# Packed first loads, and late K and Q weight blocks split on GpSimd, in a graph attention layer

### Which function is being tuned?

```python
# x: (128, 128, 512) float32, adj: (128, 128, 128) int32, 16 heads of 32
q, k, v = heads(x @ Wq + bq), heads(x @ Wk + bk), heads(x @ Wv + bv)
scores = einsum('bhqd,bhkd->bhqk', q, k) * 32 ** -0.5
scores = where(adj[:, None] == 0, -inf, scores)
out = einsum('bhqk,bhkd->bhqd', softmax(scores), v)
out = merge_heads(out) @ Wo + bo
return layernorm(x + out)        # over the last axis, no scale, no offset
```

### What was edited?

- The first K block, the first Q block and the first group of transposed x come in one DRAM tensor `early`, arranged by the host in four chunks; a chunk holds the 128 rows' worth of the K block, of the Q block and of x (128 x 768 values). Four loads replace four half-block loads and four x loads. One ScalarE and one VectorE instruction split the K and Q parts of a chunk together.
- `kq_hi` and `kq_lo` hold K and Q together; the staging places move, V's to `probsT`.
- TensorE makes six products per chunk, K and Q in turn; the two `keep_clock(1)` calls are gone, the warm-up of nine stays.
- The first four adjacency matrices come in one load (rows of 2 KB instead of 512 B); the bias load is issued by ScalarE.
- K and Q blocks 2 and 3 are split wholly by GpSimd (high and low part); before, ScalarE made the high parts and VectorE the low ones.
- The order on ScalarE and VectorE in units 0 and 1 changes: V's low parts stand between the masks of unit 0, and the turns of unit 0 between those of unit 1.

```diff
+    PAIR = 2 * P
+    STAGE = PAIR + TOK
...
+        kq_hi = sb("kq_hi", [P, 2, KC, D], F32R)
+        kq_lo = sb("kq_lo", [P, 2, KC, D], F32R)
+        vo_hi = [sb(f"w{w}_hi", [P, KC, D], F32R) for w in "vo"]
+        vo_lo = [sb(f"w{w}_lo", [P, KC, D], F32R) for w in "vo"]
...
-            if w < V and i < 2:
-                return probs[0][:, HC * (2 * i + w):HC * (2 * i + w + 1), :].rearrange("p h k -> p (h k)")
+                return probsT[:, HC * i:HC * (i + 1), :].rearrange("p h k -> p (h k)")
+            if w < V and i == 1:
+                return probs[w][:, 3 * HC:, :].rearrange("p h k -> p (h k)")
             if w < V:
                 return rows[:, GB, :] if (w, i) == (Q, 3) else v[:, GB + 2 * (i - 2) + w, :]
             return (rows[:, GB + 1, :], x_raw[:, 0, :], x_raw[:, 1, :], w_raw[:])[i]
 
-        def half_block(i):
-            return slice(i * D // 2, (i + 1) * D // 2)
+        def first_staged(c):
+
+            cells = probs[c // 2][:].rearrange("p h k -> p (h k)")
+            return cells[:, c % 2 * STAGE:(c % 2 + 1) * STAGE]
+
+        def pair_staged(c):
+
+            return first_staged(c)[:, :PAIR].rearrange("p (w m) -> p w m", w=2)
+
+        def pair_of(c):
+            return slice(P * c, P * (c + 1))
+
+        def hi_split(w, i):
+
+            return (late_hi_ready[w], i - 1) if w < V and i > 1 else (w_hi_ready[w], i + (w >= V))
+
+        def lo_split(w, i):
+            return (late_lo_ready[w], i - 1) if w < V and i > 1 else (w_lo_ready[w], i + (w >= V))
 
...
             if g == 0:
-                return probsT[:, HC * c:HC * (c + 1), :].rearrange("p h q -> p (h q)")
+                return first_staged(c)[:, PAIR:]
             return rows[:, c, :] if g == 1 else x_raw[:, c % 2, :]
...
+            def load_first(c):
+                sp.dma_start(first_staged(c), early[c]).then_inc(first_loaded[c], 16)
 
             def load_weight(w, dram, i):
                 sp.dma_start(w_staged(w, i), dram[i]).then_inc(w_loaded[w][i], 16)
 
             def load_adj(b):
-                upto(sp, mask_ready, b - GB + 1)
-                sp.dma_start(adj_in[:, b % GB, :], adj[b]).then_inc(adj_loaded[b % GB], 16)
+                sp.wait_ge(mask_ready, b - GB + 1)
+                sp.dma_start(adj_in[:, b % GB, :], adj[b // GB, :, b % GB, :]).then_inc(adj_loaded[b % GB], 16)
...
-            load_half(0, 0)
-            load_x(0, 0)
-            load_half(1, 0)
-            load_x(0, 1)
-            load_half(0, 1)
-            load_x(0, 2)
-            load_half(1, 1)
-            load_x(0, 3)
+            for c in range(KC):
+                load_first(c)
             load_weight(K, Wk, 1)
             load_weight(Q, Wq, 1)
-            sp.dma_start(bias_cols[:], bkqv).then_inc(biases_loaded, 16)
-            for b in range(GB):
-                load_adj(b)
+            sp.dma_start(adj_in[:], adj[0]).then_inc(first_adj_loaded, 16)
             for i in range(KC):
                 load_weight(V, Wv, i)
             load_weight(K, Wk, 2)
...
+            def w_high(w, i):
+                pool.wait_ge(w_loaded[w][i], 16)
+                nc.gpsimd.tensor_copy(w_hi(w, i), w_staged(w, i)).then_inc(late_hi_ready[w], 1)
+
             def w_low(w, i):
-                pool.wait_ge(w_hi_ready[w], i + 1)
-                nc.gpsimd.tensor_tensor(w_lo[w][:, i, :], w_staged(w, i), w_hi[w][:, i, :].bitcast(F32),
-                                        ALU.subtract).then_inc(w_lo_ready[w], 1)
+                pool.wait_ge(*hi_split(w, i))
+                nc.gpsimd.tensor_tensor(w_lo(w, i), w_staged(w, i), w_hi(w, i).bitcast(F32),
+                                        ALU.subtract).then_inc(lo_split(w, i)[0], 1)
...
             for b in range(GB):
                 mask(b)
+            w_high(K, 2)
+            w_low(K, 2)
+            w_high(Q, 2)
+            w_low(Q, 2)
             pool.wait_ge(cleared, 3)
-            for i in range(GB):
-                normalise(0, i)
+            normalise(0, 0)
+            normalise(0, 1)
+            w_high(K, 3)
+            w_low(K, 3)
+            normalise(0, 2)
+            normalise(0, 3)
             for u in range(1, LAST):
                 for g, c in splits_x(u - 1):
                     xT_low(g, c)
                 if u == 1:
+                    w_high(Q, 3)
+                    w_low(Q, 3)
                     mask(GB)
...
-            half_high(0, 0)
-            xT_high(0, 0)
-            half_high(1, 0)
-            xT_high(0, 1)
-            half_high(0, 1)
-            xT_high(0, 2)
-            half_high(1, 1)
-            xT_high(0, 3)
+            nc.scalar.dma_start(bias_cols[:], bkqv).then_inc(biases_loaded, 16)
+            for c in range(KC):
+                pair_high(c)
+                xT_high(0, c)
             w_high(K, 1)
-            w_high(Q, 1)
             act.wait_ge(biases_loaded, 16)
             k_out(0)
             act.wait_ge(bias_ready, 1)
             q_out(0)
+            w_high(Q, 1)
+            k_out(1)
             w_high(V, 0)
-            k_out(1)
             w_high(V, 1)
             w_high(V, 2)
             w_high(V, 3)
-            w_high(K, 2)
-            w_high(Q, 2)
-            w_high(K, 3)
+            exps(0, 0)
             q_out(1)
-            exps(0, 0)
             exps(0, 1)
             evict_v(0, A)
             exps(0, 2)
             exps(0, 3)
-            w_high(Q, 3)
             evict_v(0, B)
+            exps(1, 0)
+            k_out(2)
             xT_high(1, 0)
-            k_out(2)
-            exps(1, 0)
             exps(1, 1)
...
+            def pair_low(c):
+                dve.wait_ge(pair_hi_ready, c + 1)
+                nc.vector.tensor_tensor(kq_lo[:, :, 0, pair_of(c)], pair_staged(c),
+                                        kq_hi[:, :, 0, pair_of(c)].bitcast(F32),
+                                        ALU.subtract).then_inc(pair_lo_ready, 1)
...
-                if (u, i) == (0, 0):
-                    dve.wait_ge(w_lo_ready[K], 2)
-                    dve.wait_ge(w_lo_ready[Q], 2)
-                if (u, i) == (1, 0):
-                    dve.wait_ge(w_lo_ready[V], KC)
+                if u < 2 and i == 0:
+                    dve.wait_ge(pair_lo_ready, KC)
+                    dve.wait_ge(xT_lo_first, KC)
+                    dve.wait_ge(w_lo_ready[(K, Q)[u]], 1)
...
-            half_low(0, 0)
-            xT_low(0, 0)
-            half_low(1, 0)
-            xT_low(0, 1)
-            half_low(0, 1)
-            xT_low(0, 2)
-            half_low(1, 1)
-            xT_low(0, 3)
+            for c in range(KC):
+                pair_low(c)
+                xT_low(0, c)
             w_low(K, 1)
-            w_low(Q, 1)
             dve.wait_ge(biases_loaded, 16)
             nc.vector.tensor_scalar(scaled_bias[:], bias_cols[:, KC:2 * KC], SCALE, None,
                                     ALU.mult).then_inc(bias_ready, 1)
-            for i in range(KC):
-                w_low(V, i)
-            for i in range(GB):
-                masked_scores(0, i)
-                maxima(0, i)
-            w_low(K, 2)
+            w_low(Q, 1)
+            w_low(V, 0)
+            w_low(V, 1)
+            masked_scores(0, 0)
+            maxima(0, 0)
+            w_low(V, 2)
+            masked_scores(0, 1)
+            maxima(0, 1)
+            w_low(V, 3)
+            masked_scores(0, 2)
+            maxima(0, 2)
+            masked_scores(0, 3)
+            maxima(0, 3)
             inverse_sums(0, 0)
             inverse_sums(0, 1)
-            w_low(Q, 2)
             masked_scores(1, 0)
             maxima(1, 0)
+            inverse_sums(0, 2)
             turn(0, 0)
-            inverse_sums(0, 2)
-            w_low(K, 3)
-            turn(0, 1)
-            inverse_sums(0, 3)
-            turn(0, 2)
             masked_scores(1, 1)
             maxima(1, 1)
-            turn(0, 3)
+            inverse_sums(0, 3)
+            turn(0, 1)
             masked_scores(1, 2)
             maxima(1, 2)
-            w_low(Q, 3)
-            inverse_sums(1, 0)
+            turn(0, 2)
             masked_scores(1, 3)
             maxima(1, 3)
+            inverse_sums(1, 0)
+            turn(0, 3)
             xT_low(1, 0)
-            xT_low(1, 1)
             inverse_sums(1, 1)
...
+            def first_products(c):
+                banks = (kq_bank, oy_bank)
+                pe.wait_ge(pair_hi_ready, c + 1)
                 pe.wait_ge(xT_hi_ready, c + 1)
-                nc.tensor.matmul(qk_bank(m, w)[:], w_hi[w][:, m, P * c:P * (c + 1)], xT_hi[0][:, c, :],
-                                 start=(c == 0), stop=False)
-
-            def low_products(n, c):
-                w, m = FIRST[n]
-                pe.wait_ge(*((half_lo[n], 1) if c < KC // 2 else (w_lo_ready[w], m + 1)))
+                for w in (K, Q):
+                    nc.tensor.matmul(banks[w][:], kq_hi[:, w, 0, pair_of(c)], xT_hi[0][:, c, :],
```

(140 more changed lines are left out.)

4 lines of the change are left out of this document (removed).

### What did one profiled run look like?

The page is one execution under the profiler, slowest core; times in us unless marked ns, Lnnn a source line. Parts: engine busy times, 40 slices in busy tenths (PEclk is TensorE's granted clock), DMA queues, the critical chain, the costliest instruction groups (busy, mean ns, idle before and its releaser), DMA issues. The chain is left out here.

```text
span 232.0 us, 5372 instructions; the slowest of 8 cores (230.1 to 232.0 us)
## 1 busy us (share of the span) xinstructions
PE 221.1 (95%) x1826; PEld 176.3 (76%) x1826; DVE 184.9 (80%) x353; ACT 163.2 (70%) x622; POOL 129.4 (56%) x152
## 2 busy tenths in 40 slices
PE   7799999999999999999999999999999999999980
PEld 7478767787788878788787878788787878876760
DVE  1528899988797979998795949999695959988882
ACT  4545999996979885839296784829387583938732
POOL 1050353758556769776547358665437246598632
PEclk9999999999999999999999999999999999999997
DMA  5999625089846665676655534364355724334524
GB/s 100 290 319 330 183 62 128 16 209 248 259 100 193 130 161 123 202 188 166 158 142 132 130 81 102 93 162 112 94 135 135 223 54 93 90 89 141 136 90 181
DMA packets 29978, 34.69 MB, mean 150 GB/s; under 512 B 3456, under 2 KB 21888, under 8 KB 29952
## 3 DMA queue, kind: packets, MB, share of 16 engines
q1 hardware_dynamic: 29664, 33.84, 55.4%
q10 hardware_dynamic: 288, 0.52, 0.6%
HBM read 13.90 MB, written 4.19 MB: 78 GB/s over the span
## 5 line engine op out<-in xcount | busy, mean ns | idle before, releaser
L416 POOL TENSOR_TENSOR probs<-probs,inv_sum 128x512 f32<-128x512 f32 x62 | 65.6, 1062 | 79.4 <-DVE inv_sum L736 79.1
L575 ACT ACTIVATE probs<-probs,neg_max 128x128 f32<-128x128 f32 x256 | 99.2, 395 | 7.6 <-DVE neg_max L724 7.6
L575 ACT ACTIVATION_READ_ACCUMULATOR probs<-probs,neg_max 128x1 f32 x256 | 49.7, 194 | 0.0
L743 DVE STREAM_TRANSPOSE turned_probs<-probs 128x512 f32<-128x512 f32 x62 | 42.9, 693 | 3.6 <-POOL probs L416 2.7
L724 DVE TENSOR_REDUCE neg_max<-probs 128x4 f32<-128x512 f32 x64 | 43.9, 685 | 2.1
L716 DVE TENSOR_TENSOR probs<-scores,mask_add 128x512 f32<-128x512 f32 x64 | 42.9, 672 | 0.6 <-PE scores L1002 0.6
L542 ACT ACTIVATE k_all<-kq_bank,bias_cols 128x512 f32<-128x512 f32 (+1 forms) x15 | 10.1, 675 | 31.4 <-PE kq_bank L923 30.3
L923 PE MATMUL pT_bank<-wv_hi,xT_hi 128*128 128x512 f32 x64 | 25.4, 397 | 0.0
L923 PE MATMUL pT_bank<-wv_lo,xT_hi 128*128 128x512 f32 x64 | 25.0, 391 | 0.0
L923 PE MATMUL pT_bank<-wv_hi,xT_lo 128*128 128x512 f32 x64 | 24.9, 389 | 0.0
L923 PE MATMUL kq_bank<-xT_hi,wk_hi 128*128 128x512 f32 x56 | 23.2, 414 | 0.0
(11 more groups left out here) (142 smaller groups left out, 430.3 us busy)
## 6 DMA issues: line engine op xcount, KB each, us to landing
probsT<-turned_probs SPq DMA_DIRECT2D x124, 128.0 KB, 2.7
rows<-x SPq DMA_DIRECT2D x16, 256.0 KB, 3.9
result<-rows SPq DMA_DIRECT2D x14, 256.0 KB, 2.1
x_raw<-xT SPq DMA_DIRECT2D x8, 256.0 KB, 3.3
probsT<-xT SPq DMA_DIRECT2D x4, 256.0 KB, 5.7
adj_in<-adj SPq DMA_DIRECT2D x16, 64.0 KB, 5.3
probs<-Wv SPq DMA_DIRECT2D x4, 256.0 KB, 8.7
rows<-xT SPq DMA_DIRECT2D x4, 256.0 KB, 10.6
```

The lines of the kernel that those rows point to most:

```text
L416: nc.gpsimd.tensor_tensor(probs[two][:, heads(i), :], probs[two][:, heads(i), :], inv_sum[:, two, heads(i)].unsqueeze(2).broadcast_to([P, ...
L575: last = nc.scalar.activation(probs[two][:, h, :], probs[two][:, h, :], ACT.Exp, bias=neg_max[:, two, h:h + 1], accum_out=exp_sum[:, two, ...
L743: nc.vector.transpose(turned_probs[:, half, :, i % 2, :, :].rearrange("p b j c -> p j b c"), probs[u % 2][:, heads(i), :].rearrange("p j ( ...
```

### What were the times without the change?

| | |
|---|---|
| time, median of 3 runs | 234.08 us (233.64, 234.08, 236.16) |
| span of the profiled execution (its own time is one of such runs) | 232.0 us; the eight cores 230.1 to 232.0 us |
| granted TensorE clock, mean of core 4 (the one profiled) | 0.995 |
| busy: PE (matmul) | 221.1 us, 95% of the span |
| busy: VectorE (DVE) | 184.9 us, 80% |
| busy: ScalarE (ACT) | 163.2 us, 70% |
| busy: GpSimd (POOL) | 129.4 us, 56% |
| DMA: share of 16 engines' span in queue 1 | 55.4%; 79.8% in the first 30 us |

### What was predicted before the run?

TensorE was taken to bound the kernel nearly everywhere, with loads setting the pace in the opening. Gains of 1.8 us there and 0.5 us in units 1 and 2 gave 234.1 to 231.8 us, 8 in 10 between 229.9 and 234.0.

### Did it help?

Run time went up by 0.81%.

The kernel became slower: 236.64 us median against 234.04 us, ratio 1.0081 with a 95% interval of 1.0052 to 1.011, about 1.9 us. The forecast was 231.8 us. In some executions one die ran at a lower clock from start to end (254.79 us in one of ten here); the medians include these, while the ratios, and the rows shown, leave them out. By the medians alone the loss is 2.6 us; the ratio is used from here on.

The account below looks back on a forecast made before the run.

Parts of the forecast that it names:

- TensorE bounds the kernel, so a gain at the opening reaches the end: Whole kernel: TensorE busy all 20.00 us from 40 to 60 us, so the opening's gain should reach the end whole.
- no wait behind the opening costs over 0.2 us: TensorE's waits for other engines: nothing but the opening was read as costing over 0.2 us.
- V's products should be able to follow: Behind unit 0's first products: the single adjacency load pulls Wv forward, so V's products can follow; no size given.
- The sum: Whole kernel: 1.8 us from the opening plus 0.5 us from units 1 and 2, 2.3 us, 234.1 to 231.8 us.
- 1.8 us from the opening, with fewer loads in longer rows: Unit 0's 24 first products: last chunk about 1 us earlier, products ending near 11.7 us instead of 13.49, 1.8 us saved.
- the fourth x chunk: Opening: 3.1 of 8.6 us are waits and fillers, mostly for the second x chunk and the fourth, split at 9.77.
- 0.5 us from relieving ScalarE and VectorE in units 1 and 2: Units 1 and 2, 30 to 40 us: moving four copies and four subtractions to GpSimd returns 0.5 of 1.07 us.
- The rival: Opening to unit 2: late first chunk, lower TensorE clock, unit 2's weights delayed, 235.8 us; slower by over 1% had 0.07.

### Why was the prediction wrong?

**The main cause.** The change is slower because GpSimd's splits of block 2 of K and of Q (K2 is K's below) run at the same time as VectorE's low parts of Wv, and each of the two engines then waits for the other. A low part takes up to 1.78 us instead of 0.69. TensorE needs them at that moment, stops once or twice for 0.9 to 1.1 us, and on the two slowest cores its granted clock then falls to 0.70 and 0.74 from 25 to 30 us. With one wait added, which sends GpSimd's splits behind the low parts, the ratio to the kernel before went from 1.0081 to 0.9999, and every low part took 0.68 to 0.69 us. With the low parts also put ahead of the masks of unit 0 it was 0.9971, so the new order on VectorE has a price of about 0.3% beside the main one. The Trainium skill, "SBUF — State Buffer", section "🔬 SBUF: two separate sides", calls the ports that the two engines share an exclusive lock, held for the whole instruction; the trace agrees, as on core 6 the low part beside GpSimd's subtraction of 17.58 to 19.19 us ends at 19.74 us, 0.55 us behind it.

**It took several parts of the change together.** The splits on GpSimd in the kernel before gave 0.9993: there K2 lands at about 19.7 us, when Wv is nearly split. The packed loads alone gave 0.9946: GpSimd has no splits then. The masks between the low parts alone gave 1.0001: without a collision most cores have the slack. In the change K2 lands at 16.9 us on core 6, just as the low parts start at 17.2 us. With the masks moved behind the low parts and all else as in the change the ratio was still 1.0025 (1.0002 to 1.0048), so the loads and the splits on GpSimd make a loss together, and the order makes it larger. A further ingredient is only read from the rows and was not run by itself: ScalarE now makes Wv's first high part behind its copy of K of unit 1, so the first low part begins at 17.2 us, where with the loads alone it begins at 14.8 us.

**"TensorE bounds the kernel, so a gain at the opening reaches the end": right.** (The prediction also read that no wait behind the opening costs over 0.2 us; the list of the kernel before has one of 0.6 us, for K of unit 2.) From the scores of unit 1 to the end seven cores of the kernel before took 204.9 to 205.4 us, and all eight after took 204.9 to 205.2 us. A loss passes through in the same way.

**"V's products should be able to follow", since one adjacency load brings Wv forward: this step failed.** The prediction looked at when Wv lands, not at who splits it and what runs beside that. The diff showed both: masks put between the low parts, and two copies and two subtractions put on GpSimd, which stood idle for 10.4 us in just that stretch. The sum put this stretch at nothing; it cost 1.4 to 4.1 us, from the scores of unit 0 to those of unit 1.

**1.8 us from the opening, with fewer loads in longer rows: three times too large, as the loads did not come earlier.** The scores of unit 0 started at 15.71 us instead of 16.29 (medians of the cores), 0.6 us. The last chunk was expected about 1 us earlier, at 8.5 to 9 us. On core 4 ScalarE stopped waiting for it at 10.20 us, and in the kernel before it began the last piece of x at 9.77 us. The loads were not faster: from 5 to 10 us they moved 286 to 309 GB/s before and 237 to 263 after, from 0 to 5 us 90 to 101 before and 136 to 175 after, so about the same 2 MB in the first 10 us. Nor had TensorE waited for the fourth x chunk, as the prediction had it: on core 4 of the kernel before its two waits were 0.60 us for Q's high part and 0.65 us for the second x chunk, and from 8.87 us on it ran 18 of the 24 products without one. What was gained is that TensorE has nothing left over when the last chunk comes: on core 4 it takes 2.3 us from there to the last product's start, instead of 3.3. That is 1.0 us gained less 0.4 us lost on the chunk.

**0.5 us from relieving ScalarE and VectorE in units 1 and 2: wrong for seven cores of eight.** The 1.07 us of TensorE idle from 30 to 40 us, of which half was to come back, were read on the slowest core. This is the same stretch in the kernel before, on core 0 (length, then busy us of TensorE, its weight loads, VectorE, ScalarE, GpSimd):

```profile
30.00:40.00 10.00, 10.00 (x72) 8.09 (x71) 9.65 (x19) 9.64 (x39) 4.75 (x6) 1.00 0.47 107
```

TensorE was full there on five cores, and at least 9.80 us of 10 on two more. Core 4 alone did gain 1.4 us behind the scores of unit 1 (206.4 to 205.0 us), and it had set the span of 232.0 us; the next core stood at 231.5 us. But nothing shows that moving the splits did it: with the splits left on ScalarE and VectorE and only the loads packed, TensorE was full there too, on the six cores read, and with the splits alone on GpSimd it stood still for 0.4 us on cores 5 and 7. The splits on GpSimd alone gave 0.9993 with an interval across 1.

**The rival (a late first chunk, a clock that falls behind the warm-up, unit 2's weights late, 235.8 us)** came near in time but not in place. The first chunk did come later (first product on core 4 at 5.38 us, 4.89 before), but the last of its six products started at 7.33 us there and the second chunk's x was split only at 7.9 us, so it cost nothing; the granted clock is 1.00 in every window up to 20 us on all cores, and unit 2's weights were in time. The clock did fall, 20 us later, behind waits that the rival didn't have.

What stays open: whether the last 0.25% between the change with its two repairs (0.9971) and the loads alone (0.9946) is real. Their intervals overlap, and they ran in different sessions. Open, too, is why the kernel before had a core with a lowered clock (0.983 to 0.988 in the mean) in 13 of 29 executions while the repaired kernels had none in 30; part of the repaired kernels' ratios may lie there. And no row shows why two of the four cores with two waits lost the clock and two kept it.

### What carries over to other kernels?

An idle engine is not free when its work holds up the busy one: before work goes to GpSimd, look at which VectorE operations with both inputs in SBUF run at the moment when its data lands, and whether TensorE needs their results then. An earlier load changes what runs beside what, so parts that are harmless alone have to be judged together. And read the stretch that a gain is to come from on all cores: the slowest core's waits may be its own, and here the next core was only 0.5 us faster.

### What did the runs show of the hardware?

- The two engines both lose: a low part of 0.69 us took up to 1.78 us, GpSimd's subtraction 1.61 instead of 1.28, its copy 1.07 instead of 0.61. A mask with one operand in PSUM kept 0.68 us beside GpSimd's copy. The core's share of the loss hung on which engine started first: a longest low part of 1.78 us where GpSimd did, by 0.05 to 0.27 us, and 1.10 us where VectorE did.
- The same program with the same two waits of 0.9 to 1.1 us lost the clock on two cores (0.70 and 0.74 from 25 to 30 us) and not on two others (1.00). It cost about 1.5 us: from the scores of unit 0 to those of unit 1 these took 13.5 and 13.6 us, the others 12.0 and 12.2.
- With four loads of 384 KB in rows of 3 KB in place of eight of 128 and 256 KB, each core still moved about 2 MB in the first 10 us.
